# The last product of a turn as 16 tiles of 32 by 32 in four PSUM banks, one step sooner, and the scan's last tile in two halves

**Profile.** The page is one execution under the profiler, slowest core; times in us unless marked ns, Lnnn a source line. Parts: engine busy times, 40 slices in busy tenths (PEclk is TensorE's granted clock), DMA queues, the critical chain, the costliest instruction groups (busy, mean ns, idle before and its releaser), DMA issues. The chain is left out here.

```text
span 817.2 us, 19347 instructions
## 1 busy us (share of the span) xinstructions
PE 707.7 (87%) x7937; PEld 523.0 (64%) x7937; DVE 452.1 (55%) x939; ACT 365.7 (45%) x683; POOL 273.0 (33%) x396
## 2 busy tenths in 40 slices
PE   4999799999999973569997789989689958999988
PEld 2566477777777743558877777736268746656544
DVE  3566768878976734554432735873023324465664
ACT  2667677876877711533330703561024311223232
POOL 5889609686940000033320143422720060000000
PEclk9999999999999975879998999978879978799999
DMA  6450062131000001020000020007321020403225
GB/s 215 110 159 1 1 188 73 53 103 53 1 0 1 1 1 32 8 106 2 0 1 2 18 78 4 4 1 280 116 61 39 26 55 8 104 26 79 81 57 122
DMA packets 28687, 46.42 MB, mean 57 GB/s; under 512 B 4321, under 2 KB 15585, under 8 KB 27969
## 3 DMA queue, kind: packets, MB, share of 16 engines
q1 hardware_dynamic: 27584, 43.22, 18.6%
q0 software_dynamic: 1024, 2.10, 0.9%
HBM read 40.06 MB, written 5.25 MB: 55 GB/s over the span
## 5 line engine op out<-in xcount | busy, mean ns | idle before, releaser
L544 DVE TENSOR_TENSOR front_hlo<-front_a,front_hhi 128x512 fp32r<-128x512 f32 x144 | 113.5, 790 | 52.7 <-ACT front_hhi L451 50.8
L444 ACT ACTIVATE front_a<-front_up,front_b 128x512 f32<-128x512 f32 x144 | 99.0, 688 | 34.3 <-PE front_up L296 24.8
L451 ACT CAST front_hhi<-front_a 128x512 fp32r<-128x512 f32 x144 | 88.0, 611 | 0.0
L294 PE MATMUL front_y<-front_hhi,front_whi 128*128 128x512 f32 x144 | 59.5, 413 | 8.0 <-DVE front_hlo L544 8.0
L294 PE MATMUL front_up<-front_thi,front_whi 128*128 128x512 f32 x144 | 63.5, 441 | 2.1 <-DVE front_tlo L499 2.1
L295 PE MATMUL front_up<-front_tlo,front_whi 128*128 128x512 f32 x144 | 58.2, 404 | 0.0
L296 PE MATMUL front_up<-front_thi,front_wlo 128*128 128x512 f32 x144 | 58.1, 403 | 0.0
L296 PE MATMUL front_y<-front_hhi,front_wlo 128*128 128x512 f32 x144 | 57.4, 399 | 0.0
L295 PE MATMUL front_y<-front_hlo,front_whi 128*128 128x512 f32 x144 | 57.3, 398 | 0.0
L1011 POOL TENSOR_TENSOR down_hs<-kron_H,zero 128x512 f32<-128x512 f32 x16 | 21.1, 1324 | 77.8 <-POOLq L62 52.4
L1687 PE MATMUL back_y<-back_hb,sorted_ew 128*128 128x512 f32 x80 | 41.6, 605 | 2.3 <-DVE back_hb L1870 2.3
(11 more groups left out here) (325 smaller groups left out, 1634.7 us busy)
## 6 DMA issues: line engine op xcount, KB each, us to landing
front_gate<-gate_rows SPq DMA_DIRECT2D x8, 1024.0 KB, 15.0
back_gate<-gate_rows SPq DMA_DIRECT2D x8, 1024.0 KB, 11.9
front_raw<-in_e_w SPq DMA_DIRECT2D x9, 512.0 KB, 4.4
sorted_w<-in_e_wp SPq DMA_DIRECT2D x8, 544.0 KB, 8.0
front_raw<-in_k_tab SPq DMA_DIRECT2D x4, 1024.0 KB, 4.8
kdn_wdown<-in_k_wdown SPq DMA_DIRECT2D x1, 2048.0 KB, 8.5
by_slot<-down_blank SPq DMA_DIRECT2D x1, 1472.0 KB, 7.6
from_slot<-sorted_yT SPq DMA_DIRECT2D x5, 256.0 KB, 2.3
```

The lines of the kernel that those rows point to most:

```text
L294: nc.tensor.matmul(out, left[0], right[0], start=start, stop=False)
L444: nc.scalar.activation(a[:, u % 3, :], up[:, u % 3, :], ACT.Gelu_apprx_tanh, bias=b1[:, u % UNITS:u % UNITS + 1]).then_inc(s_act, 1)
L451: nc.scalar.copy(hhi[:, u % 3, :], a[:, u % 3, :]).then_inc(s_hi, 1)
L544: tt(hlo[:, u % 3, :], a[:, u % 3, :], hhi[:, u % 3, :].bitcast(F32), ALU.subtract).then_inc(s_lo, 1)
```

**Timings so far.**

- time, median of 3 runs (lowest to highest): 819.53 us (817.35 to 821.59)
- profiled execution: its time, its span: 819.31 us, 817.2 us
- busy over the span: TensorE, VectorE, ScalarE, GpSimd: 87%, 55%, 45%, 33%
- 467 to 556 us, the joined stage: span: 89.0 us
- busy there: TensorE, VectorE, ScalarE, GpSimd: 78.3, 51.9, 36.4, 34.8 us
- granted TensorE clock: whole span, joined stage: 0.93, 0.92

**Task.**

```python
# layer 1, kmoe, the "down" call: two experts a token, each a Kronecker product A x B^T
Y = jnp.einsum('nkoi,nij,nkpj->nkop', A[idx], xs, B[idx])     # xs: 64 x 64, Y: 32 x 32 by blocks
out = jnp.einsum('nkop,nk->nop', Y, probs) * scale + bias
x = x + out
# layer 2, along the 32 steps of a sequence
f = sigmoid(x @ W_f.T + b_f);  i = sigmoid(x @ W_i.T + b_i);  cand = x @ W_h.T + b_h
s = f + i + eps
L = cumsum(log(f / s + eps), axis=1)
hidden = cumsum(exp(L[:, -1:] - shifted(L)) * (i / s * cand), axis=1) + exp(L) * initial
```

**Change tried.** The last product's 16 matmuls contracted all 128 rows of `pys` with a 0/1 matrix (`foldn`). Now each takes 32 rows of it and a 32 by 32 block of the identity; the four row groups write four different PSUM banks, and four column groups go to 32 rows of output each. `pr` takes four banks instead of two, `py` and `pre` one instead of two, so two waits (`s_y`, `s_pys`) come a turn earlier. The product follows two steps after its turn's start instead of three, and is issued after the first product of the step. The scan's last tile is taken as two halves of 8 sequences, and its six projections go to three banks. Projections of the other tiles use one bank and are issued at other places of the step. The constant `foldn` is gone from the constants that are loaded.

```diff
-        pv, py, pr = m.ps("pv", [P, 2, BANK]), m.ps("py", [P, 2, BANK]), m.ps("pr", [P, 2, BANK])
-        pre = m.ps("pre", [P, 2, BANK])
+        pv, py, pr = m.ps("pv", [P, 2, BANK]), m.ps("py", [P, BANK]), m.ps("pr", [P, 4, BANK])
+        pre = m.ps("pre", [P, BANK])
...
-        tile_of = lambda a, k: a[:, k * C:(k + 1) * C, :]
+        tiles = [(k * C, C) for k in range(NT - 1)] + [((NT - 1) * C + k * C // 2, C // 2) for k in range(2)]
+        tile_of = lambda a, k: a[:, tiles[k][0]:sum(tiles[k]), :]
         flat = lambda a, k: tile_of(a, k).rearrange("p n t -> p (n t)")
         back = lambda a: a[:, ::-1]
-
-        def ready(s, lag):
-
-            k, rest = divmod(s - lag - TB, TB)
-            return k if rest == 3 and 0 <= k < NT else None
-
-        END = TURNS + 3
+        bank = lambda k, g: pre[:] if k < NT - 1 else (pv[:, 0, :], pv[:, 1, :], pre[:])[(3 * k + g) % 3]
+
+        def due(s, lag):
+
+            return [k for k in range(len(tiles)) if s - lag == (TB * k + TB + 2 if k < NT - 1 else TURNS + 1)]
+
+        def due_early(s, lag):
+
+            return [k for k in due(s, lag) if k < NT - 1]
+
+        END = TURNS + 2
 
...
             def project(k, g):
                 u = 3 * k + g
-                if u >= 2:
-                    pe.wait_ge(s_act, u - 1)
-                nc.tensor.matmul(pre[:, u % 2, :], w[:, g, :], x[:, :, k * C:(k + 1) * C], start=True, stop=True).then_inc(s_pre, 1)
+                if u >= 1 and k < NT - 1:
+                    pe.wait_ge(s_act, u)
+                elif k >= NT - 1 and u >= 3 * NT - 1:
+                    pe.wait_ge(s_act, u - 2)
+                lo, n = tiles[k]
+                nc.tensor.matmul(bank(k, g)[:, 0:n * T], w[:, g, :], x[:, :, lo:lo + n], start=True, stop=True).then_inc(s_pre, 1)
 
             def fold(v):
                 pe.wait_ge(s_pys, v + 1)
-                if v >= 2:
-                    pe.wait_ge(s_y, v - 1)
+                if v >= 1:
+                    pe.wait_ge(s_y, v)
                 cols = pys[:, v % 2, :].rearrange("p (b t c) -> p b t c", t=8, c=4)
                 for c in range(4):
-                    out = pr[c * 32:(c + 1) * 32, v % 2, 0:32 * BPT].rearrange("p (b n t) -> p b n t", n=4, t=8)
                     for n in range(4):
-                        last = nc.tensor.matmul(out[:, :, n, :], K["foldn"][:, 32 * n:32 * (n + 1)], cols[:, :, :, c],
-                                                start=True, stop=True, skip_group_check=True)
+                        src = slice(E64 * (n % 2) + 32 * (n // 2), E64 * (n % 2) + 32 * (n // 2) + 32)
+                        last = nc.tensor.matmul(pr[c * 32:(c + 1) * 32, n, 0:8 * BPT].rearrange("p (b t) -> p b t", t=8),
+                                                K["ident"][src, src], cols[src, :, :, c], start=True, stop=True)
                 last.then_inc(s_pr, 1)
 
...
             def products_y(v):
                 pe.wait_ge(s_vs, v + 1)
-                if v >= 2:
-                    pe.wait_ge(s_pys, v - 1)
+                if v >= 1:
+                    pe.wait_ge(s_pys, v)
...
             for s in range(END + 2):
-                if 0 <= s - 3 < TURNS:
-                    fold(s - 3)
                 if s < TURNS:
                     products_v(s)
-                if 0 <= s - 1 < TURNS:
-                    products_y(s - 1)
-                k = ready(s, 0)
-                if k is not None:
+                for k in due_early(s, 0):
                     if k == 0:
                         pe.wait_ge(s_w, 48)
                     pe.wait_ge(s_y, TB * (k + 1))
                     project(k, 0)
+                for k in due_early(s, 1):
+                    project(k, 2)
+                if 0 <= s - 2 < TURNS:
+                    fold(s - 2)
+                if 0 <= s - 1 < TURNS:
+                    products_y(s - 1)
+                for k in due_early(s, 0):
                     project(k, 1)
-                k = ready(s, 1)
-                if k is not None:
-                    project(k, 2)
+                if s == END - 1:
+                    pe.wait_ge(s_y, TURNS)
+                    for k in due(s, 0):
+                        for g in range(3):
+                            project(k, g)
             with pe.Fori(0, 5) as _:
                 for n in range(2):
-                    nc.tensor.matmul(pv[:, n, :], w[:, n, :], x[:, 8 * n:8 * n + 8, :].rearrange("p t n -> p (t n)"), start=True, stop=True)
+                    nc.tensor.matmul(pr[:, n, :], w[:, n, :], x[:, 8 * n:8 * n + 8, :].rearrange("p t n -> p (t n)"), start=True, stop=True)
 
...
             def add(v):
                 dve.wait_ge(s_pr, v + 1)
                 tb, ng = part(v)
-                xs = x[:, tb * 8:(tb + 1) * 8, ng * C:(ng + 1) * C].rearrange("p t n -> p n t")
-                tt(xs, xs, pr[:, v % 2, 0:32 * BPT].rearrange("p (n t) -> p n t", t=8), ALU.add).then_inc(s_y, 1)
+                xs = x[:, tb * 8:(tb + 1) * 8, ng * C:(ng + 1) * C].rearrange("p t (b n) -> p n b t", b=BPT)
+                tt(xs, xs, pr[:, :, 0:8 * BPT].rearrange("p n (b t) -> p n b t", t=8), ALU.add).then_inc(s_y, 1)
 
             for s in range(END + 7):
-                if 0 <= s - 3 < TURNS:
-                    add(s - 3)
                 if s < TURNS:
                     weigh(s)
-                k = ready(s, 1)
-                if k is not None:
+                if 0 <= s - 2 < TURNS:
+                    add(s - 2)
+                for k in due(s, 1):
                     dve.wait_ge(s_act, 3 * k + 2)
...
-                    scan(back(flat(till, k)), back(flat_still), back(flat(f, k)), 0.0, ALU.mult, ALU.add).then_inc(s_scan, 1)
-                k = ready(s, 3)
-                if k is not None:
-                    dve.wait_ge(s_scan, 3 * k + 1)
+                    scan(back(flat(till, k)), back(still_of(k)), back(flat(f, k)), 0.0, ALU.mult, ALU.add).then_inc(s_back, 1)
+                for k in due(s, 3):
+                    dve.wait_ge(s_back, k + 1)
                     tt(flat(till, k), flat(till, k), flat(both, k), ALU.subtract).then_inc(s_scan, 1)
...
             def gate(k, g):
                 act.wait_ge(s_pre, 3 * k + g + 1)
                 dst, fn = ((f, ACT.Sigmoid), (i_, ACT.Sigmoid), (cand, ACT.Identity))[g]
-                nc.scalar.activation(tile_of(dst, k), pre[:, (3 * k + g) % 2, :].rearrange("p (t n) -> p n t", n=C), fn,
+                nc.scalar.activation(tile_of(dst, k), bank(k, g)[:, 0:tiles[k][1] * T].rearrange("p (t n) -> p n t", t=T), fn,
                                      bias=b[:, g:g + 1]).then_inc(s_act, 1)
...
+                for k in due_early(s, 0):
+                    gate(k, 0)
+                for k in due_early(s, 1):
+                    gate(k, 2)
                 if 0 <= s - 1 < TURNS:
                     v = s - 1
                     act.wait_ge(s_py, v + 1)
                     if v >= 2:
                         act.wait_ge(s_pr, v - 1)
-                    nc.scalar.copy(pys[:, v % 2, :], py[:, v % 2, 0:32 * BPT]).then_inc(s_pys, 1)
-                k = ready(s, 0)
-                if k is not None:
-                    gate(k, 0)
+                    nc.scalar.copy(pys[:, v % 2, :], py[:, 0:32 * BPT]).then_inc(s_pys, 1)
+                for k in due(s, 0):
+                    if k >= NT - 1:
+                        gate(k, 0)
                     gate(k, 1)
-                k = ready(s, 1)
-                if k is not None:
-                    gate(k, 2)
+                    if k >= NT - 1:
+                        gate(k, 2)
...
```

More of the change, by code:

```diff
@@ L977, in down_scan @@
         s_hs, s_pv, s_vs, s_py, s_pys, s_pr, s_y = (m.sem(k) for k in ("hs", "pv", "vs", "py", "pys", "pr", "y"))
-        s_w, s_zero, s_keep, s_pre, s_act, s_both, s_info, s_log, s_scan, s_exp, s_grown = (
-            m.sem(k) for k in ("w", "zero", "keep", "pre", "act", "both", "info", "log", "scan", "exp", "grown"))
+        s_w, s_zero, s_keep, s_pre, s_act, s_both, s_info, s_log, s_back, s_scan, s_exp, s_grown = (
+            m.sem(k) for k in ("w", "zero", "keep", "pre", "act", "both", "info", "log", "back", "scan", "exp", "grown"))
         block = m.block()
@@ L1020, in _ @@
                     pool.memset(still[:, :, T - 1:T], 0.0).then_inc(s_keep, 1)
-                k = ready(s, 3)
-                if k is not None:
+                for k in due(s, 3):
                     pool.wait_ge(s_act, 3 * k + 3)
                     nc.gpsimd.tensor_tensor(flat(cand, k), flat(cand, k), flat(i_, k), ALU.mult).then_inc(s_info, 1)
-                k = ready(s, 6)
-                if k is not None:
+                for k in due(s, 6):
                     pool.wait_ge(s_exp, 2 * k + 2)
-                    nc.gpsimd.tensor_tensor(tile_of(total, k), tile_of(total, k), cond[:, k * C:(k + 1) * C]
-                                            .rearrange("p (n o) -> p n o", o=1).to_broadcast([P, C, T]), ALU.mult).then_inc(s_grown, 1)
```

(53 more changed lines are left out.)

**Forecast.** It took TensorE's work to bound the early turns and VectorE, shared with the scan, the later ones. Gains of 5.5, 3, 2.5 and 2.5 us made 13.5, less about 1 us: 807 us, 801 to 813 in 8 of 10 cases.

**Effect.** Change in run time: +0.58%.

The changed kernel takes 823.87 us (median of 20 runs, 821.57 to 830.71); the kernel before, run beside it, takes 819.58 us (20 runs). The ratio is 1.0058, with a 95% interval of 1.0041 to 1.0075: the change makes the kernel slower by 0.6%.

A forecast was written before the change was run, and what follows sets the result against it.

The forecast's parts named there:

- TensorE's work sets the pace, and 0.85 us less of it a turn is 5.5 us in seven turns.: Seven turns before the first projection: overlapping small tiles cut the last product from 1.34 to 0.48 us a turn, near 5.5 us.
- The busy share of 89%: Joined stage, 475 to 490 us: TensorE busy 13.29 of 15 us at full clock, taken as sign that it sets the pace.
- The eight later turns win 3 us.: Later eight turns, VectorE shared with the scan: at most its idle 14% can be won, 3 us of some 27.
- Single banks cost about 1 us.: Single banks make the product wait for its add; about 1 us taken off the summed gain of 13.5 us.
- One step less and three banks at the end bring 2.5 us.: Stage's end: giving the product one step less and spreading its work over three projection banks should bring 2.5 us.
- The halves win 2.5 us.: Last add to last scan's start, 14.5 us: one half's VectorE work covers the other's ScalarE and GpSimd work, 2.5 us.
- All of it reaches the end.: The next stage starts only when this one ends, so the whole gain, 13.5 us less about 1, should reach the end.
- The rival that I had named: Small tiles don't overlap (42 ns or more each), single banks add a wait a turn, halves double fixed scan costs: 823 us; no separate chance.

**Why the prediction was wrong.**

It said 807 us, 12 us faster; the kernel became 4.3 us slower by the medians. The main cause of the loss: with a single PSUM bank for the projections, TensorE waits inside a step until ScalarE has read the projection before, and that read stands behind the scan's Exp and a table load in ScalarE's order. It is a third wait that moved forward in the diff (`s_act`, `u` instead of `u - 1`). With the old product in place, giving the projections two banks again shortened turns 10 to 15 from 28.37 to 22.33 us and the kernel from 824.33 to 819.99 us. That the expected 12 us did not come even then has other causes, told below.

**"TensorE's work sets the pace, and 0.85 us less of it a turn is 5.5 us in seven turns."** (Seven times 0.85 is 5.95; the sum took 5.5.) This is the step that failed first. The work did shrink, by 0.95 us a turn, from 1.33 to 0.38 us. But of the turns without a projection, TensorE already paused in most before the change, inside the middle product and with "issue" as the reason:

```profile
489.35 0.72 PE L1076 MATMUL down_py<-kron_GB,down_vs 64*32 64x32 f32 x48
490.56 0.35 PE L1076 MATMUL down_py<-kron_GB,down_vs 64*32 64x32 f32 x16 [0.49 <-issue]
```

These rows of the kernel before are a wait for instructions. A batch of products with no semaphore inside it stopped in the middle, and in the changed kernel the place came a little earlier turn by turn: after 20, 19, 17 and 16 of 64 records. From one pause to the next TensorE does 126 or 127 matmul records and as many weight loads, close to 256 instructions. The instruction queue moves blocks of 16 KB (0.93 MB in 57 packets over the execution), and in 10 us, 476 to 486, of the changed kernel nothing else is moved:

```profile
GB/s 0 0 0 0 0 0 66 0 0 0 0 0 0 0 0 0 0 0 0 0 66 0 0 0 0 0 0 0 0 0 0 0 0 0 0 0 0 66 0 0
DMA packets 3, 0.05 MB, mean 5 GB/s; under 512 B 0, under 2 KB 0, under 8 KB 0
...
q8 instruction: 3, 0.05, 2.0%
```

The first row has a figure for each quarter of a microsecond: the packets start at 477.7, 481.2 and 485.4 us. They take about 1 us each, and the pauses end at 480.07, 483.73 and 487.76 us, 1.2 to 1.4 us after one has landed. Between 466 and 530 us, in all eight profiles, each of the 49 pauses of over 0.15 us put down to "issue" ends 1.2 to 1.6 us after such a packet has landed. With 16 matmuls more a turn, 1024 more matmul and weight-load records over the stage, the queue moved 61 packets instead of 57: four more, 256 records for each.

Turns 2 to 6 took 3.97 us each before, 3.76 changed, 3.63 with the old product in the new order, and 4.85 with 16 matmuls more a turn. The differences between the first three mean nothing: the changed kernel with its last tile whole, whose turns 2 to 6 are the same code, took 3.95. The length follows the number of instructions and not their work. The Trainium skill, "Runtime: NRT & Kernel Launch", section "Instruction fetch mechanics", says that an engine's instructions are refilled in 16 KiB blocks of 256; the trace agrees (16 KB packets, 126 to 127 pairs between pauses). The page also says that the cost of crossing a block is mostly hidden; here it is not, 1.25 to 1.58 us a block in the changed kernel's early turns. The busy share of 89% that I argued from had a pause of 0.4 to 0.5 us a turn in it, and looked like a bound by work because the two limits lay within half a microsecond.

**"The eight later turns win 3 us."** They lost instead: turn 10 to the last add took 37.9 us against 32.1, for the bank. With the old product and two projection banks it took 32.3 us. Small tiles together with two projection banks were not run, so whether the tiles would win there once the bank is back stays open; they take four banks, and both kernels use eight in all.

**"Single banks cost about 1 us."** This term was mis-sized. I priced the wait of the last product for its own add, which took 0.4 us in 50 us of the changed kernel's profile, and not that of the projection for its gate (ScalarE's read of the projection before). The changed kernel loses 2.53 us at one projection and 2.18 at the next such, and for some us after the first of these pauses the clock is at the lower of its two levels (1.2 instead of 2.4 GHz), as the doubled durations show. The first tile, projected while no scan ran yet, paid nothing of the kind: its step takes 5.12 us with one bank and 5.24 with two.

**"One step less and three banks at the end bring 2.5 us."** The runs show no gain. From turn 15 to the last add are 9.79 us instead of 12.39, but two of the third tile's projections, 2 us of TensorE, now stand ahead of turn 15 instead of behind it. Over both stretches, turn 10 to the last add, the new order with the old product and two projection banks took 32.3 us, against 32.1 before. The step that failed: the last turn now falls together with the third tile's Ln on ScalarE, and its last product waits for a copy that stands behind them; the last add then stands behind the same scan as before. ScalarE's and TensorE's rows of the changed kernel:

```profile
533.75 1.28 ACT L1174 ACT_TABLE_LOAD   x1 [1.85 <-DVE tables_space L1140]
...
535.58 0.61 ACT L1175 ACTIVATE tables_space<-tables_space 128x512 f32<-128x512 f32 x1
536.10 0.25 ACT L1190 COPY down_pys<-down_py 128x128 f32<-128x128 f32 x1
...
536.40 0.39 PE L1053 MATMUL down_pr<-down_pys,ident 32*32 32x32 f32 x32 [2.93 <-ACT down_pys L1190]
```

What the new order did win lies ahead of turn 10: 34.7 to 35.7 us in six kernels that have it, with either product, against 37.09 in the one profile of the kernel before. Why is not shown.

**"The halves win 2.5 us."** They won nothing: 20.26 us with them, 20.18 with the last tile whole, 18.08 before. The step that failed is taking the last tile's chain as if it were alone. One step sooner also means that the third tile's scan still has its Exps, its last scan and its final add to do, and in-order engines do them in the middle of the last tile's chain. The last gate does end sooner, 6.3 us after the last add instead of 7.6, but from there to the first Ln are 3.8 us instead of 1.3, for the third tile's Exps and their table load stand between. The rest takes 10.2 us instead of 9.2, with the third tile's final add, 1.03 us of VectorE, now inside it. Doing the Exps earlier moved the loss and did not remove it. That the shorter distance between the tiles is the cause was not isolated by a run.

**"All of it reaches the end."** Some 1.5 us more were lost behind the stage. The keep-busy matmuls, a loop that TensorE runs while the scan of the last tile ends, began earlier against the rest, took 8.75 us instead of 10.11, and ran out 5.84 us before the stage ended (1.24 before), and the router's product, the next stage's first, took 6.96 us instead of 5.49 at a granted clock of 0.50 instead of 0.65. In the kernel with the old product and two projection banks, three more rounds of that loop brought it from 6.97 to 5.59 us.

The rival that I had named, small tiles that don't overlap and cost 42 ns each, did not happen: they cost 13 ns. The single banks made TensorE wait at two projections and not in every turn, and the halves lost nothing. That its 823 us are close to the measured time is luck.

**What to carry to other kernels.**

Before shortening an engine's work, look inside its batches for pauses that the profile puts down to "issue": where they recur every 256 instructions, faster instructions win nothing and more of them cost time (16 more matmuls a turn: 7 us); that fewer would help was not tried. A bank or buffer given up must be priced by what the engine that empties it does at that moment, in program order, and not by the length of the read. When a stage gets shorter at its end, look again at what filled the gap, such as keep-busy work sized for the old length.

**What the runs showed of the hardware.**

- TensorE ran short of instructions at about three 16 KB blocks in 10 us: turns of 256 records took 3.63 us on average with 3.3 us of work and 3.76 us with 2.4 us, and the pauses ended 1.2 to 1.6 us after a block had landed.
- 16 products of 32 by 32 tiles in four banks took 0.38 us against 1.33 us for the same number over all 128 rows, 13 ns an instruction against 42.
- A pause of 5.83 us ahead of the router's product left it at a granted clock of 0.50 throughout (6.97 us); after a pause of 0.70 us the clock was 0.63 on average and it took 5.59 us.
- VectorE's scan of 512 columns took 2.35 us while GpSimd worked beside it on 512 columns for 1.67 us, and 1.21 us where GpSimd stood idle. No run varied this alone.
